# Graph network with residual norms: groups of 256 edge slots for 512

### What is the reference?

```python
# part 1: three layers of a graph network, then residual and norm
deg = segment_sum(ones, dst, n);  inv_deg = 1 / clip(deg, 1)
for l in range(3):
    neigh = segment_sum(h[src], dst, n) * inv_deg
    h = h @ Ws_self[l] + neigh @ Ws_neigh[l] + bs[l]      # relu but for the last
x = layernorm(x + h)
# part 2 is called with (x, src, dst, ...): idx_i = src, idx_j = dst
xs = x[:, :C] @ W_in2f_s;  xv = einsum(x[:, C:], W_in2f_v)       # C = 128
h = softplus(f_ij @ Wf1 + bf1) - log 2
W = (h @ Wf2 + bf2) * rcut_ij
x_ij = messages of xs[idx_j], xv[idx_j], direction, W     # 8 x 128 of them are used
agg = segment_sum(x_ij, idx_i, n)
S, V = agg @ W1_s, agg @ W1_v;  S = softplus(S) - log 2;  S, V = S @ W2_s, V @ W2_v
x = layernorm(x + concat(S, V))
```

### Which lines change?

Groups have two tiles (256 slots) instead of four, and there are 92 of them, 184 tiles in all. In the counting stage the addition of the stored counts and their store go by slices of 512, 512 and 256 columns, each with its own wait; VectorE makes all one-hots. In the edge stage the loop still goes over four tiles (46 times), and holds two groups: the sums of tiles 0 and 1 go to banks 4 and 5, those of tiles 2 and 3 to banks 6 and 7, and VectorE adds each pair to the aggregate. Degrees are summed once, ahead of the first layer, with a matrix of ones as stationary side and the counts moving; VectorE takes the diagonal of the result.

```diff
-    gt = 4
+    gt = 2
     gsz = gt * P
     groups = (n_edges + nb * (gsz - 1)) // gsz
-    groups += 1 - groups % 2
+    groups += groups % 2
...
             def one_hots(g, h):
-                atleast(dve, s["group_summed"], g - 1)
+                atleast(dve, s["group_summed"], NS * (g - 1))
                 for k in range(GT):
                     t = g * GT + k
-                    v.tensor_scalar(oh_dst[:, h * GT + k, :], iota_n[:, :], dst1[:, bass.ds(t, 1)], None,
+                    v.tensor_scalar(oh_own[:, h, k, :], iota_n[:, 0:P], own1[:, bass.ds(t, 1)], None,
                                     ALU.is_equal).then_inc(s["one_hots"], 1)
-                    if k < 2:
-
-                        v.tensor_scalar(oh_own[:, h, k, :], iota_n[:, 0:P], own1[:, bass.ds(t, 1)], None,
-                                        ALU.is_equal).then_inc(s["one_hots"], 1)
+                    v.tensor_scalar(oh_dst[:, h, k, :], iota_n[:, :], dst1[:, bass.ds(t, 1)], None,
+                                    ALU.is_equal).then_inc(s["one_hots"], 1)
...
+            own_degree = x_in[:, :, :].rearrange("p u n -> p (u n)")[:, 0:NP].rearrange("p (b n) -> p b n", b=NB)
+            dve.wait_ge(s["deg_summed"], 1)
+            step(v.tensor_tensor(own_degree, psf[:, 0:NP].rearrange("p (b n) -> p b n", b=NB),
+                                 ident[:, :].rearrange("p (a n) -> p a n", a=1).to_broadcast([P, NB, P]), ALU.mult))
+            step(v.tensor_reduce(small[:, 9, :], own_degree, axis=AX.X, op=ALU.add))
...
-            def add_sums(g, h):
-                dve.wait_ge(s["edges_summed"], GT * (g + 1))
-                atleast(dve, s["agg_added"], g)
-                b = block_of(v, two, g, h == 1)
+            def add_sums(g, u):
+                n = 2 * g + u
+                b = block_of(v, two, n, u == 1)
+                dve.wait_ge(s["edges_summed"], GT * n + GT)
+                atleast(dve, s["sums_taken"], n)
+                dve.sem_inc(s["dve_turns"], 1)
                 a = agg[:, bass.ds(b * NA, NA)]
-                v.tensor_tensor(a, a, psf[:, (4 + 2 * h) * 512:(6 + 2 * h) * 512], ALU.add).then_inc(s["agg_added"], 1)
+                v.tensor_tensor(a, a, psf[:, (4 + 2 * u) * 512:(6 + 2 * u) * 512], ALU.add).then_inc(s["sums_taken"], 1)
...
                 messages(g, h, 0)
                 messages(g, h, 1)
+                if not is_first:
+                    add_sums(g - 1, 1)
                 if not is_last:
                     finish_hidden(g + 1)
                 messages(g, h, 2)
                 messages(g, h, 3)
-                if not is_first:
-                    add_sums(g - 1, 1 - h)
...
+                add_sums(g, 0)
...
             def count_group(g, h, counts, same):
...
-                atleast(pe, s["counts_stored"], g)
-                pe.sem_inc(s["pe_turns"], 1)
-                for a, z in COUNT_SLICES:
-                    last = mm(psf[:, 1536 * h + a:1536 * h + z], same, counts[:, bass.ds(b * NP + a, z - a)],
-                              start=False, stop=True)
-                last.then_inc(s["group_summed"], 1)
+                for i, (a, z) in enumerate(COUNT_SLICES):
+                    atleast(pe, s["counts_stored"], NS * (g - 1) + i + 1 if not isinstance(g, int) or g else 0)
+                    pe.sem_inc(s["pe_turns"], 1)
+                    mm(psf[:, 1536 * h + a:1536 * h + z], same, counts[:, bass.ds(b * NP + a, z - a)],
+                       start=False, stop=True).then_inc(s["group_summed"], 1)
...
+            def count_degrees(counts, all_ones_):
+
+                for a, z in COUNT_SLICES:
+                    for j in range(NB):
+                        last = mm(psf[:, a:z], all_ones_, counts[:, j, a:z], start=(j == 0), stop=(j == NB - 1))
+                last.then_inc(s["deg_summed"], 1)
...
-                            if degrees and part == 0:
-                                mm(ps[:, bank - 1, 2 * b:2 * b + 2], AT_r[:, j, b * P:(b + 1) * P], ones_r[:, :],
-                                   start=(j == 0), stop=(j == NB - 1))
...
             def sums(g, h, k):
...
-                if k == 0:
-                    atleast(pe, s["agg_added"], g - 1)
-                first, last_k = k == 0, k == GT - 1
-                bank = 4 + 2 * h
+                first, last_k = k % GT == 0, k % GT == GT - 1
+                if first:
+                    atleast(pe, s["sums_taken"], 2 * g + k // GT - 1)
+                bank = 4 + 2 * (k // GT)
```

More of the change, by code:

```diff
@@ L44, in over_groups @@
 def over_groups(engine, groups, body):
+    assert groups % 2 == 0 and groups >= 6
     body(0, 0)
     body(1, 1)
-    with engine.Fori(0, (groups - 5) // 2, 1) as i:
+    with engine.Fori(0, (groups - 4) // 2, 1) as i:
         body(2 * i + 2, 0)
         body(2 * i + 3, 1)
-    body(groups - 3, 0)
-    body(groups - 2, 1)
-    body(groups - 1, 0)
+    body(groups - 2, 0)
+    body(groups - 1, 1)
 def gnn_resnorm(nc, x, src, dst, edge_f, edge_r, edge_w, ws_self, ws_neigh, bs,
@@ L64, in gnn_resnorm @@
     T = G * GT
+    KT = 2 * GT
+    SG = T // KT
+    SSZ = KT * P
     NP = NB * P
@@ L68, in gnn_resnorm @@
     SLICES = [(s, min(s + 512, NP)) for s in range(0, NP, 512)]
-    assert C == P and D == 4 * P and ET % NB == 0 and GSZ == 1 << SH and LAYERS == 3 and 2 * T <= 512
+    assert C == P and D == 4 * P and ET % NB == 0 and GSZ == 1 << SH and KT == 4 and LAYERS == 3 and 2 * T <= 512
     CT = ET // NB
@@ L107, in gnn_resnorm @@
         ident_r = sb("ident_r", [P, P], F32R)
-        ones_r = sb("ones_r", [P, 2], F32R)
+        ones_r = sb("ones_r", [P, P], F32R)
         half = sb("half", [P, 1])
@@ L194, in gnn_resnorm @@
         o += 2 * PER_BATCH * P
-        PAD_PARTS = 12
+        PAD_PARTS = 8
         assert T % PAD_PARTS == 0
@@ L201, in gnn_resnorm @@
         DEAD_BLOCKS = (head_end - R_AT) // (4 * NP)
[L204 to L207, removed]
+        oh_dst = at(R_WS, "oh_dst", [P, 2, GT, NP], BF16)
+        oh_own = at(R_WS + 4 * GT * NP, "oh_own", [P, 2, GT, P], BF16)
         COUNT_SLICES = [(a, min(a + 512, NP)) for a in range(0, NP, 512)]
+        NS = len(COUNT_SLICES)
         X = at(R_WN, "X", [P, NB, D])
@@ L229, in gnn_resnorm @@
         wf1_part = at(o + 5120, "wf1_part", [P, 2, P], F32R)
-        rows = at(R_WS, "rows", [P, 2, GT, D])
+        rows = at(R_WS, "rows", [P, 2, KT, D])
         o = R_HT
[L232 to L239, removed]
+        hid = at(o, "hid", [P, 2, 2, SSZ], F32R)
+        o += 16 * SSZ
+        h_full = at(o, "h_full", [P, SSZ])[:, :]
+        o += 4 * SSZ
+        f_t = at(o, "f_t", [P, SSZ], F32R)[:, :]
+        o += 4 * SSZ
+        h_exp, h_ln = (at(o + 4 * SSZ * i, f"hid_{i}", [P, SSZ])[:, :] for i in range(2))
+        o += 8 * SSZ
         h_abs = x_in[:, :, 3 * P:]
[L242 to L245, removed]
+        rec_f = at(o, "rec_f", [P, KT, 4, 32])
+        o += 4 * KT * P
+        rec_hi = at(o, "rec_hi", [P, KT, NF], F32R)
+        o += -(-4 * KT * NF // 64) * 64
         assert o <= R_HT + 4 * K * NP
@@ L271, in gnn_resnorm @@
             "rec_loaded",
-            "one_hots", "own_abs", "own_hots", "group_summed", "counts_stored", "deg_summed", "inv_ready",
+            "one_hots", "group_summed", "counts_stored", "deg_summed", "inv_ready",
             "many_ready", "h_turned", "ht_hi", "ht_done", "g_ready", "g_hi",
             "g_done", "own_ready", "own_copied", "dense_ready", "mean_ready", "dense_step", "h_ready", "z_ready", "x_turned", "xt_copied", "var_ready", "std_ready", "x1_ready", "table_ready", "table_copied",
-            "table_written", "prep", "staged_f", "f_turned", "ft_copied", "hid_ready", "turns", "pe_turns",
+            "table_written", "prep", "staged_f", "f_turned", "ft_copied", "hid_ready", "turns", "pe_turns", "dve_turns",
             "hid_abs", "hid_exp", "hid_ln", "hid_done", "w_ready", "msg_ready", "dot_step", "dot_begun", "act_turns", "hid_full", "hid_hi", "rec_hi",
-            "va_ready", "edges_summed", "agg_added", "agg_zeroed", "filter_prep", "idx_copied",
+            "va_ready", "edges_summed", "agg_added", "sums_taken", "agg_zeroed", "filter_prep", "idx_copied",
             "agg_turned", "agg_copied", "s_ready", "s_step", "v_copied", "sv_ready", "o_ready",
             "z_step", "out_ready", "written")}
-        gathered = [[sem(f"gathered_{h}_{k}") for k in range(GT)] for h in range(2)]
+        gathered = [[sem(f"gathered_{h}_{k}") for k in range(KT)] for h in range(2)]
         block = ctx.enter_context(nc.Block())
@@ L459, in edge_group @@
             def edge_group(g, h):
-                left = G - 1 - g if isinstance(g, int) else G
+                left = SG - 1 - g if isinstance(g, int) else SG
                 if left >= 1:
                     copy_index(g + 1, 1 - h)
-                for k in range(GT):
+                for k in range(KT):
                     if left >= 1:
@@ L498, in _ @@
             split_hidden(0, 0)
-            over_groups(pool, G, edge_group)
```

(54 more changed lines are left out.)

46 lines of the change are left out of this document (17 added, 29 removed).

### What did one profiled run look like?

How to read it: one execution, slowest core, us unless ns; L and a number is a source line. 1 busy time by engine, 2 the same in 40 slices (tenths; PEclk the granted TensorE clock), 3 DMA queues, 4 the chain that set the end, 5 groups by cost and what they waited for, 6 DMA issues and landing times.

```text
span 1264.0 us, 20923 instructions
## 1 busy us (share of the span) xinstructions
PE 1159.4 (92%) x4726; PEld 745.4 (59%) x4727; DVE 958.2 (76%) x2397; ACT 700.8 (55%) x1681; POOL 526.2 (42%) x547
## 2 busy tenths in 40 slices
PE   1898888888999999999699999999999999999985
PEld 0565544544787787788655555555555555555564
DVE  9999977777433223234589999999999999999935
ACT  4455467777322112200567777777777777777644
POOL 2677788884000000000255555555555555555400
PEclk9998989999999999999889999999999999999988
DMA  7221111110101000010633233332323332323302
GB/s 258 66 47 34 12 12 11 11 11 7 35 2 42 34 2 25 18 34 16 230 110 94 89 89 93 100 99 90 91 86 99 100 98 86 92 90 100 83 1 82
DMA packets 38717, 84.59 MB, mean 67 GB/s; under 512 B 9037, under 2 KB 15509, under 8 KB 38413
## 3 DMA queue, kind: packets, MB, share of 16 engines
q0 software_dynamic: 21760, 56.41, 16.3%
q1 hardware_dynamic: 16906, 27.50, 6.3%
HBM read 72.45 MB, written 11.24 MB: 66 GB/s over the span
## 4 chain that ended last, share of the span: by engine, by line
PE 84%; DVE 10%; issue 2%; ACT 1%; POOL 0%; DMA 0%; DVEq 0%; ACTq 0%
PE ps L1375 14%; PE ps L1376 14%; PE ps L1288 12%; PE ps L1362 11%; PE ps L1252 9%; PE ps L1181 9%; DVE spread L894 5%; PE ps L1360 4%; PE ps L1257 2%; PE ps L1200 2%; PE ps L1346 2%; PE ps L1172 1%; PE ps L1354 1%; PE ps L1417 1%; DVE lo_hot L891 1%
## 5 line engine op out<-in xcount | busy, mean ns | idle before, releaser
L454 POOL DMA_INDIRECT rows<-node_rows,gather_idx x204 | 198.7, 974 | 83.1 <-POOL gather_idx L449 38.6
L1362 PE MATMUL ps<-WF,hid 128*128 128x512 f32 x612 | 215.3, 460 | 0.0
L1376 PE MATMUL ps<-msg,hot 128*128 128x512 f32 x408 | 208.3, 592 | 0.0
L1375 PE MATMUL ps<-msg,hot 128*128 128x512 f32 x408 | 208.1, 591 | 0.0
L726 ACT ACTIVATE msg<-msg,rec 128x128 f32<-128x128 f32 x612 | 198.2, 387 | 8.3 <-DVE msg L1079 8.2
L1288 PE MATMUL ps<-GN,AT_r 128*128 128x512 f32 x600 | 153.5, 406 | 3.4 <-DVE GN L877 3.4
L1362 PEld LDWEIGHTS ps<-WF,hid 128*128 128x128 f32 x612 | 117.7, 192 | 48.5 <-issue 33.8
L953 DVE TENSOR_SCALAR oh_dst<-iota_n,dst 128x1280 bf16<-128x1280 int16 x204 | 118.9, 603 | 35.6 <-PE ps L1257 35.5
L1252 PE MATMUL ps<-oh_dst,oh_own 128*128 128x512 bf16 (+1 forms) x612 | 121.4, 349 | 21.2 <-issue 14.1
L1376 PEld LDWEIGHTS ps<-msg,hot 128*128 128x128 f32 x408 | 77.2, 189 | 97.8 <-issue 97.8
L440 POOL DMA_INDIRECT edge_slots<-erec_b,row_i x96 | 122.7, 1278 | 29.3 <-issue 29.3
(11 more groups left out here) (214 smaller groups left out, 2040.3 us busy)
## 6 DMA issues: line engine op xcount, KB each, us to landing
x_in<-in_x SPq DMA_DIRECT2D x18, 256.0 KB, 3.9
edge_slots<-pads SPq DMA_DIRECT2D x12, 272.0 KB, 7.0
rec<-edge_slots SPq DMA_DIRECT2D x1, 3264.0 KB, 10.4
rows<-node_rows,gather_idx POOLq DMA_INDIRECT x204, 3.4
raw<-in_L_gnn_Ws_neigh SPq DMA_DIRECT2D x3, 1024.0 KB, 6.5
node_rows<-TAB SPq DMA_DIRECT2D x10, 256.0 KB, 2.6
out<-X SPq DMA_DIRECT2D x9, 256.0 KB
raw<-in_L_gnn_Ws_self SPq DMA_DIRECT2D x2, 1024.0 KB, 5.1
```

The lines of the kernel that those rows point to most:

```text
L454: pool.indirect_dma_start(out=rows[:, h, k, :], out_offset=None, in_=table[:, :], in_offset=bass.IndirectOffsetOnAxis(ap=gather_idx[:, h, ...
L1362: last = mm(ps[:, 2 + k % 2, :], hid[:, h, h_part, k * P:(k + 1) * P], WF[:, w_part, :, :], start=False, stop=(j == 2))
L1375: mm(ps[:, bank, :], own, msg[:, k, M_SA:M_SA + 4, :], start=first, stop=last_k)
L1376: mm(ps[:, bank + 1, :], own, msg[:, k, M_SA + 4:M_ALL, :], start=first, stop=last_k).then_inc(s["edges_summed"], 1)
```

### How fast was the old version?

| | before |
|---|---|
| time of the profiled execution | 1265.78 us |
| its span in the trace | 1264.0 us |
| TensorE matmuls busy | 1159.4 us (92%) |
| VectorE busy | 958.2 us (76%) |
| ScalarE busy | 700.8 us (55%) |
| GpSimd busy | 526.2 us (42%) |
| chain that ended last | TensorE 84%, VectorE 10% |
| window 650 to 1200 us | TensorE 550.00 us busy, VectorE 516.21 us, granted clock 1.00 |
| VectorE one-hot of `dst`, 204 times | 603 ns each |
| VectorE one-hot of the own row, 128 x 128, in the counting stage | 303 ns each |

### What happened to the run time?

The edit cost 9.2% of the run time.

The kernel after takes 1381.95 us, median of 4 runs (1380.97 to 1383.71), against 1265.74 us before: ratio 1.0924, 95% interval 1.0900 to 1.0947. The range of the prediction ended at 1356 us.

The account below looks back on a forecast made before the run. The prediction took TensorE to bound the counting and edge stages, where most changes. Its terms, counting, degrees, sort and edges, summed as 1265.8 + 25 - 5 - 5 + 45 = 1326 us, range 1297 to 1356.

Parts of the forecast that it names:

- Fewer tiles save, more additions cost: Whole kernel: 184 tiles for 204 save 56 us of edges at equal cost per tile, but additions to the aggregate double.
- Counting: Counting stage: a new group costs 1.19 + 0.83 = 2.02 us; 92 take 186 us against 163, +23 and about +2.
- three waits in place of one: Counting stage: waiting separately for each slice of the stored counts adds about 2 us.
- Edges: Edge stage: VectorE awaits sums, TensorE idles; four tiles take 13.1 to 13.5 us, 603 to 621 against 572, +45.
- allowed for GpSimd: Edge stage: GpSimd may hold VectorE up; no separate size given, included in the stage's +45 us.
- the half with the hidden row: Edge loop, two of four tiles: wait, addition 1.21, hidden row 0.68 and next messages make 6.7 to 6.9 us.
- the other half: Edge loop, the other two tiles: features turned but no hidden row, 6.4 to 6.6 us.
- turning the features: Edge loop, the two tiles without hidden row: this work adds 0.42 us.
- Degrees: Degree sums: 100 matmuls of 174 ns go, thirty wide ones come; at most 9 us less, partly hidden now, -5.
- sort: Sort stage: its one-hots get 184 columns for 204, -5 us.
- One-hots fit under TensorE: Counting stage: VectorE's one-hots, 184 x (0.60 + 0.30) = 166 us, stay below TensorE's 186 us.

### Why was the prediction wrong: the direction was right, one chain was left out and two terms were too small?

The kernel became slower, 1381.95 us for 1265.74, by 116.2 us; 60 us more were forecast, and at most 1356 us. **The main cause: the two additions that close a group came before what they need was ready. In the counting stage (56.4 us of the loss) TensorE's addition of the stored counts waits for ScalarE's store of the group before, a chain that the matmuls of four tiles had just covered and those of two tiles don't. In the edge stage (71.9 us) VectorE's addition to the aggregate was placed one tile before TensorE has the sums.** With the additions to the aggregate one tile later the new kernel took 1316.68 us, with the counting additions reading a fixed operand (so that the counts are not accumulated) 1325.51 us, and with both 1259.01 us, at 92 groups, 0.5% under the old kernel.

**Fewer tiles save, more additions cost: right, and nearly even.** 184 tiles for 204 and 92 closing additions for 51 in each stage leave 164.0 us of counting (166.2 before) and 580.1 us of edges (575.2 before) once the waits are gone. The tiles saved pay for about what the new groups add: 41 more additions of 1.22 us in the edge stage are 50 us of VectorE's time. How the rest divides was not measured.

**Counting, +25 us forecast, +56.4 measured. The failed step: the cost of a group was added up from TensorE's busy time, 1.19 us for two tiles and 0.83 for the additions, 2.02 us.** As TensorE's work this was too high: with the additions reading a fixed operand a group took 1.68 us. The 3.20 us of an old group, from which it was derived, were an average of 2.76 and 3.64 us; every second group had a gap of 0.72 us with a register load in it, and that was counted as the cost of tiles. But the stage has a chain across engines, which the sum put at nothing: additions, ScalarE's store of the sum, the next group's additions that read it. With one store per group it measured 2.69 us. In the old kernel twelve tile matmuls ran meanwhile, and the shorter groups took 2.76 us of TensorE's work alone, just enough to cover it; six matmuls end after 1.25 us, and TensorE waits. With slices a group takes 2.42 us, 222.6 us for 92, against 165.4 us when the counts aren't read back. The forecast had about 2 us for three waits in place of one, as overhead; what is waited for was the limit. ScalarE at 57% busy in the stage (125.78 us of 222.57) was no sign of slack, since its 1.36 us of stores per group lie on the chain.

**Edges, +45 us forecast, +71.9 measured. The mechanism was right, two terms of the sum were too small.** It was said that VectorE would come to the addition before TensorE has the sums, wait, add, and leave TensorE without messages. Moved one tile later, where the sums are ready, the same additions give back 67 of the stage's 647 us. In the old kernel the same early place for its 51 additions, with nothing added, made it 121.5 us slower. In the stage, 31 to 49 us more were worked out and 45 put in. But 13.1 to 13.5 us were forecast for four tiles and 14.07 measured. First, the addition starts 0.34 to 0.35 us after the sums have ended, twice in four tiles; nothing was put in for that. Second, GpSimd: the third tile's `x_in` instruction on VectorE takes 1.06 us for 0.34, while GpSimd's subtraction for the hidden rows (1.26 us) runs. The old kernel lost as much beside the same subtraction (`hot`, 1.31 us for 0.28), but there VectorE ran ahead of TensorE and even waited for it (0.63 us at one tile in the stretch read); now it lies on the only chain. Only some microseconds in all were allowed for GpSimd. The two make 0.7 us each, together more than the 0.6 to 1.0 us by which a loop of four tiles was missed. The difference has a place: in the loop read, the half with the hidden row took 7.7 us (TensorE's turns begin at 950.5 and 958.22) for 6.7 to 6.9 forecast, the other half 6.3 us (to 964.53) for 6.4 to 6.6, since turning the features, put at 0.42 us in that half, ran at 955.78 while TensorE was idle anyway.

The Trainium skill, "SBUF — State Buffer", section "SBUF: two separate sides", says that a VectorE instruction with two inputs in SBUF and a GpSimd instruction that reads SBUF exclude each other for the length of the one that came first. The trace agrees: that `x_in` instruction has both inputs in SBUF, begins at 956.59 inside GpSimd's 956.24 to 957.50, and ends at 957.65.

**Degrees, -5 us forecast, -5.8 measured; sort, -5 and -2.6.** Right in sign and near in size.

**One-hots fit under TensorE: right.** The list of waits names them ahead of every second counting group, with 0.89 to 0.96 us idle, but by count of groups they belong to the next one. Moving TensorE's register load of the block numbers from ahead of the tile matmuls to behind them took 16.6 us off the stage, and the trace has the load inside the gap; when no wait for a store stood in front of it, the gap closed with the load in its old place. It is part of the same loss.

**Open:** with the additions to the aggregate one tile later the edge stage still takes 580.0 us, above the 541 us that were worked out for VectorE's own load; VectorE is busy for 525.7 us of it. A wait of 0.84 us on average, 36.8 us in all, stands at 44 of the additions, and in the trace VectorE's load of block numbers goes with it. What it would give back to move that load was not tried.

### What carries over to other kernels?

Before a group is halved, list the chains that close a group across engines (sum, add or store, next sum) with the delay between engines at each step, and compare each with the work that one group leaves to cover it: 2.7 us of chain was free beside 2.76 us of TensorE's work in a group of four tiles; beside 1.7 us it cost 85 us in the stage (250.4 for 165.4), and 57 us when the store went by slices. An addition placed in an in-order stream goes where its operand has long been ready; in a place ahead of that it cost 67 us here and over 120 us in the old kernel. Between two engines that run side by side, a wait in one becomes a wait in the other, so price the whole loop, delays included, and not the sum of busy times.

### What did the runs show of the hardware?

- From the end of TensorE's sums, as the trace models it, to the start of the waiting VectorE addition it took 0.34 to 0.35 us; from the counting additions to ScalarE's store 0.27 us, and from the store's end to the next additions 0.34 us (253.08 + 1.24 = 254.32 to 254.66).
- A load of block numbers into a register took 0.30 to 0.31 us itself in TensorE's queue (168.8 us in the trace of the kernel after), but TensorE idled 0.89 to 0.96 us around it where it followed additions that waited for a store, about 0.7 us in the old kernel, and some 0.2 us where the additions ahead of it had no such wait or it was moved behind matmuls already issued. The Trainium skill, "Advanced Engine Details and Errata", section "Engine Queue Depths", gives TensorE a queue of 64 instructions; that instructions already issued run on over such a load agrees with the two runs in which the gap closed. The depth itself no run here shows.
- The profile of the new kernel named VectorE's one-hot as what ended the idle time of 0.90 us ahead of a counting group, within 0.02 us (one-hot from 250.95 to 251.50, matmul at 251.52), and it was a coincidence: both followed the same additions by nearly the same delay. Counting instructions from the start of the stage told it apart before a run did.
